# Where a mixture-of-experts stage gets its weights' high and low parts: made in the stage, or made in the attention before it and kept in DRAM

## The diff under test

In each pair of the attention, SyncE loads one expert's raw weights in two halves of 608 columns into the left part of `wraw`, which is free after this pair's split. ScalarE casts a half to the high part at the end of units 1 and 3, GpSimd subtracts it in place for the low part, and SyncE stores both to a DRAM tensor. The load of the next pair's weights waits for these stores. The expert stage asks for all eight experts' parts at its start (1216 KB each), without waits, and the splitting there is gone.

```diff
+        WH = WX // 2
+        staged = t["wraw"][:, 0:3 * WH]
+        wx_low = (staged[:, 0:WH], staged[:, 2 * WH:3 * WH])
+        wx_hi = staged[:, WH:2 * WH].bitcast(F32R)
...
+                def split_expert(it):
+                    for half in range(2):
+                        sp.dma_start(wx_low[half], d["wx"][bass.ds(it, 1), :, half * WH:(half + 1) * WH].rearrange(
+                            "a p n -> (a p) n")).then_inc(wx_loaded[half], 16)
+                    for half in range(2):
+                        parts = t["wx_dram"][bass.ds(it, 1), :, :, half * WH:(half + 1) * WH].rearrange("e p a n -> (e p) a n")
+                        sp.wait_ge(wx_split, it * 2 + (half + 1))
+                        sp.dma_start(parts[:, 0, :], wx_hi.bitcast(F32)).then_inc(wx_stored, 16)
+                        sp.dma_start(parts[:, 1, :], wx_low[half]).then_inc(wx_stored, 16)
...
                     sp.wait_ge(w_ready[2], it + 1)
+                    split_expert(it)
+                    sp.wait_ge(wx_stored, it * 64 + 64)
                     sp.dma_start(wraw[:, :, :], d["w1p"][bass.ds(it + 1, 1)].rearrange("a p k n -> (a p) k n")
...
+                def high_half(half, it):
+                    act.wait_ge(wx_loaded[half], it * 16 + 16)
+                    if half:
+                        act.wait_ge(wx_stored, it * 64 + 32)
+                    nc.scalar.copy(wx_hi, wx_low[half]).then_inc(wx_high, 1)
...
                         gate_of(u, it)
+                        if u in (1, 3):
+                            high_half(u // 2, it)
...
+                def low_half(half, it):
+                    pool.wait_ge(wx_high, it * 2 + (half + 1))
+                    nc.gpsimd.tensor_tensor(wx_low[half].bitcast(F32R), wx_low[half], wx_hi.bitcast(F32), ALU.subtract
+                                            ).then_inc(wx_split, 1)
...
+                        if u in (1, 3):
+                            low_half(u // 2, it)
...
                 for e in range(E):
-                    if e == 1:
-                        sp.wait_ge(s_low, FS)
-                    if e >= 2:
-                        wait_lows(sp, e - 2)
-                    sp.dma_start(xraws[e % 2], d["wx"][e]).then_inc(raw_loaded[e % 2], 16)
+                    sp.dma_start(wx[:, :, e, :].bitcast(F32), t["wx_dram"][e]).then_inc(wx_loaded, 16)
...
-                for e in range(E):
-                    wait_lows(pe, e)
+                pe.wait_ge(wx_loaded, 16 * E)
...
-                def w_higher(e):
-                    act.wait_ge(raw_loaded[e % 2], (e // 2 + 1) * 16)
-                    nc.scalar.copy(wx[:, 0, e, :], xraws[e % 2]).then_inc(w_high, 1)
...
-                            act.wait_ge(w_vector, E)
+                            act.wait_ge(s_low, FS)
...
-                def w_lower(e):
-                    dve.wait_ge(w_high, e + 1)
-                    nc.vector.tensor_tensor(wx[:, 1, e, :], xraws[e % 2], wx[:, 0, e, :].bitcast(F32), ALU.subtract
-                                            ).then_inc(w_vector, 1)
```

More of the change, by code:

```diff
@@ L1365, in attention1_stage @@
         empty_set, emptied_rows = n.sem("empty_set"), n.sem("emptied_rows")
+        wx_loaded, wx_high, wx_split, wx_stored = n.sems("wx_loaded", 2), n.sem("wx_high"), n.sem("wx_split"), n.sem("wx_stored")
         def bank(task):
@@ L1439, in _ @@
                 sp.wait_ge(w_ready[2], PAIRS)
+                split_expert(PAIRS - 1)
+                sp.wait_ge(wx_stored, PAIRS * 64)
                 for i in range(2):
@@ L2260, in experts_stage @@
         wx = n.sb("wx", [P, 2, E, WX], F32R)
-        xraw = n.sb("xraw", [P, WX], F32)
         spare_r = t["wop"][:, :, :, :].rearrange("p a k n -> p (a k n)")
@@ L2280, in experts_stage @@
         LATE = FS * (B - 1)
-        xraws = (xraw[:, :], raw[:, 0:WX])
         rows_dram = t["rows_dram"].rearrange("(b p) n -> b p n", p=P)
@@ L2285, in experts_stage @@
         s_high, s_low = n.sem("s_high"), n.sem("s_low")
-        raw_loaded, w_high, w_vector = n.sems("raw_loaded", 2), n.sem("w_high"), n.sem("w_vector")
+        wx_loaded = n.sem("wx_loaded")
         g_made, u_made = n.sem("g_made"), n.sem("u_made")
@@ L2304, in wsh @@
             return w_first[:, a, :] if f == 0 else (w_second, w_third)[a][:, :]
-        def wait_lows(eng, e):
-            eng.wait_ge(w_vector, e + 1)
         def turned_rows(j, part):
@@ L2597, in _ @@
                 weigh(0)
-                w_higher(0)
                 silu(0)
@@ L2607, in _ @@
                 weigh(1)
-                w_higher(1)
                 norm_ht(2)
@@ L2617, in _ @@
                 norm_high(3)
-                w_higher(2)
                 weigh(2)
@@ L2621, in _ @@
                 high(2)
-                w_higher(3)
                 copy_logits(3)
@@ L2625, in _ @@
                 silu(3)
-                w_higher(4)
-                w_higher(5)
                 weigh(3)
@@ L2632, in _ @@
                 high(4)
-                w_higher(6)
                 silu(5)
-                w_higher(7)
                 high(5)
@@ L2770, in _ @@
                 lower(1)
-                w_lower(0)
                 hide(2)
-                w_lower(1)
                 choose(2)
@@ L2778, in _ @@
                 lower(2)
-                w_lower(2)
-                w_lower(3)
                 output(0)
@@ L2786, in _ @@
                 lower(3)
-                w_lower(4)
-                w_lower(5)
                 hide(4)
@@ L2794, in _ @@
                 lower(5)
-                w_lower(6)
-                w_lower(7)
                 output(2)
@@ L2911, in build @@
             "y_dram": nc.dram_tensor("expert_results", ((2 + E) * B * S, D), F32, kind="Internal").ap(),
+            "wx_dram": nc.dram_tensor("expert_weight_parts", (E, P, 2, WX), F32, kind="Internal").ap(),
             "decay_dram": nc.dram_tensor("decay_masks", [H1, P, S], F32, kind="Internal").ap(),
```

## The program it belongs to

```python
logits = jnp.einsum('th,eh->te', x, gate_w)
topk_w, topk_idx = lax.top_k(jax.nn.softmax(logits, -1), 2)
topk_w = topk_w / (topk_w.sum(-1, keepdims=True) + 1e-20)
cw = jnp.zeros((T, 8)).at[jnp.arange(T)[:, None], topk_idx].add(topk_w)
def body(acc, ew):
    w1e, w2e, cwe = ew                      # 256 x 352, 176 x 256
    g, u = jnp.split(x @ w1e, 2, axis=-1)
    return acc + cwe[:, None] * (jax.nn.silu(g) * u @ w2e), None
moe, _ = lax.scan(body, jnp.zeros_like(x), (w1, w2, cw.T))
out = moe + shared
```

## The kernel as it stood

| | before |
|---|---|
| median of runs, us | 1176.97 |
| the profiled execution's span, us | 1168.4 |
| TensorE matmuls busy | 1062.5 us (91%) |
| VectorE busy | 919.3 us (79%) |
| ScalarE busy | 734.3 us (63%) |
| GpSimd busy | 334.3 us (29%) |
| expert stage's first work / first tile turned, us from the start | 986.0 / 1050.3 |
| moved by the DMA engines | 72.16 MB |
| a pair's weights, 1024 KB, from issue to landing | 5.8 us |

### One profiled run, no edit

One profiled execution on the slowest core, in us unless ns is written; L12 is line 12 of the kernel. 1 busy time (PEld: TensorE's weight loads), 2 busy tenths in 40 slices (PEclk: granted clock), 3 DMA queues, 4 the chain that ended last, 5 costly groups with the idle time before them and its releaser, 6 DMA issues. The chain is left out here.

```text
span 1168.4 us, 21636 instructions
## 1 busy us (share of the span) xinstructions
PE 1062.5 (91%) x7268; PEld 909.7 (78%) x7268; DVE 919.3 (79%) x1860; ACT 734.3 (63%) x1390; POOL 334.3 (29%) x346
## 2 busy tenths in 40 slices
PE   5979787778999999999999999999999998869994
PEld 4645555556888899899899989989988986659993
DVE  6787889857778778778778778778778787987775
ACT  5577686766666666666666666666666654635650
POOL 3375545443311111101101111110111134753440
PEclk9699798988999999999999999999999998989997
DMA  7110000109704004004004004004001000454436
GB/s 280 68 46 14 12 9 15 41 2 103 120 1 128 10 10 118 9 9 118 9 9 118 9 9 118 9 9 118 9 9 38 1 1 22 134 183 117 122 93 224
DMA packets 62325, 72.16 MB, mean 62 GB/s; under 512 B 21841, under 2 KB 49617, under 8 KB 61234
## 3 DMA queue, kind: packets, MB, share of 16 engines
q1 hardware_dynamic: 58850, 61.90, 20.8%
q0 software_dynamic: 3408, 9.39, 2.1%
HBM read 36.39 MB, written 32.78 MB: 59 GB/s over the span
## 5 line engine op out<-in xcount | busy, mean ns | idle before, releaser
L1475 PE MATMUL all_psum<-all_h_parts,attn_wp 128*128 128x512 f32 x1140 | 297.5, 396 | 0.0
L1647 ACT CAST attn_pp<-attn_p 128x512 fp32r<-128x512 f32 (+3 forms) x256 | 117.4, 459 | 198.0 <-DVE attn_p L1746 196.0
L1475 PEld LDWEIGHTS all_psum<-all_h_parts,attn_wp 128*128 128x128 f32 x1140 | 209.8, 189 | 39.7
L1885 POOL TENSOR_TENSOR all_gate<-all_gate,attn_sq 128x512 f32<-128x512 f32 x64 | 84.8, 1325 | 503.9 <-ACT attn_sq L1658 503.8
L1727 DVE TENSOR_TENSOR attn_pp<-attn_p,attn_pp 128x512 fp32r<-128x512 f32 (+3 forms) x256 | 198.1, 774 | 6.5 <-ACT attn_pp L1647 6.5
L1554 PE MATMUL all_psum<-attn_qkp 128*128 128x512 f32 (+3 forms) x768 | 164.8, 323 | 3.7 <-DVE attn_qkp L1727 3.7
L1501 PE MATMUL all_psum<-attn_pp,attn_vp 128*128 128x512 f32 (+3 forms) x768 | 163.8, 322 | 1.0 <-DVE attn_pp L1727 0.5
L1501 PEld LDWEIGHTS all_psum<-attn_pp,attn_vp 128*128 128x128 f32 x768 | 129.4, 189 | 21.6 <-issue 1.2
L1554 PEld LDWEIGHTS all_psum<-attn_qkp 128*128 128x128 f32 x768 | 124.8, 190 | 12.5 <-issue 4.3
L1746 DVE TENSOR_TENSOR attn_p<-all_psum,attn_mask 128x512 f32<-128x512 f32 (+3 forms) x256 | 123.7, 483 | 2.0 <-PE all_psum L1554 0.8
L1003 DVE TENSOR_REDUCE front_top<-all_psum 128x2 f32<-128x256 f32 (+3 forms) x128 | 100.7, 816 | 25.5 <-PE all_psum L650 25.4
(11 more groups left out here) (374 smaller groups left out, 1825.0 us busy)
## 6 DMA issues: line engine op xcount, KB each, us to landing
expert_rows<-attn_empty SPq DMA_DIRECT2D x8, 2080.0 KB, 11.3
all_wraw<-in_w1p SPq DMA_DIRECT2D x8, 1024.0 KB, 5.8
all_yacc<-expert_rows SPq DMA_DIRECT2D x39, 130.5 KB, 2.3
attn_mask<-decay_masks SPq DMA_DIRECT2D x16, 256.0 KB, 2.7
experts_wx<-expert_results SPq DMA_DIRECT2D x6, 512.0 KB, 7.9
experts_xraw<-in_wx SPq DMA_DIRECT2D x4, 608.0 KB, 4.2
all_wraw<-in_wx SPq DMA_DIRECT2D x4, 608.0 KB, 5.2
all_x<-in_x SPq DMA_DIRECT2D x4, 512.0 KB, 7.3
```

The source lines that it names most:

```text
L1475: last = nc.tensor.matmul(out, wp[:, a, k, col:col + P], hh[:, c, k, b * S:(b + 1) * S], start=(m == 0), stop=(m == 5))
L1647: nc.scalar.copy(pp[:, u % 2, 0, cols], p[:, cols]).then_inc(p_hi, 1)
L1885: nc.gpsimd.tensor_tensor(cols, cols, sq[:, h, :], ALU.add).then_inc(summed, 1)
```

## On the chip

New time over old: 1.008, so slower.

The changed kernel took 1186.78 us (median of four runs, 1181.9 to 1190.58), the kernel before 1177.08 us beside it: a ratio of 1.008, interval 1.006 to 1.0099. It is slower by some 9.7 us; 1173.5 us had been forecast. The profiled execution has a span of 1188.8 us. It is the slowest of the four (1190.58 us), and the first profile of the kernel before (1168.4 us) is shorter than the median run time suggests, so the 20 us between the two profiles overstate the difference; what follows compares stretches.

The account below looks back on a forecast made before the run. It took TensorE to bound the attention and the later of two chains, TensorE's down projections or GpSimd's scatters, the expert stage up to its first turned tile. Sum: 1177.0 minus 4 plus 0.5, about 1173.5 us, between 1167.5 and 1179.5.

Parts of the forecast that it names:

- ScalarE and GpSimd have room in the attention for the casts and subtractions: Second attention, TensorE busy throughout: per pair two ScalarE casts of about 0.6 us and two GpSimd subtractions of 1.5 us fit.
- The loads and stores of parts fit into a pair of 86 us: Attention: these transfers and the later load of the next pair's weights fit in each pair; attention 0 to 1 us longer.
- The expert stage gets 3 to 4 us shorter: Expert stage: dropping eight casts and eight subtractions, mostly off the path, brings the first turned tile 3 to 4 us earlier.
- GpSimd's scatters are nearly fixed: Expert stage: 32 scatters, back to back until 1043.25 before the row loads, lose only subtraction stretching, 2 to 3 us.
- the later of two chains decides: Before the first turned tile: TensorE's down projections with VectorE's gating lose 3 to 5 us, GpSimd's scatters 2 to 3.
- The rival: 10 MB asked for at once crowd out the rest: Expert stage's start: loads crowd scatters and instruction loads, first tile some 8 us later, 1184 us; slower by over 0.5%: 0.13.
- the forecast's 40 to 58 us: Expert stage: time for the 10 MB of parts to load, from 1 MB landing in 5.8 us; in before 1046.

## Afterwards

### Why the prediction was wrong

The main cause of the measured time: in the first pair of heads, and only there, ScalarE stands 12.6 us on the load of the first half of an expert's weights, TensorE runs dry for 8.7 us behind it and then has half its clock for some 6 us, and the first pair takes 112.6 us instead of 100.7. With only that pair's two half splits moved from the ends of units 1 and 3 to those of 3 and 4, the pair takes 100.7 us and the kernel 1173.74 us, a ratio to the kernel before of 0.9975 (0.9955 to 0.9996), against 1.008 (1.006 to 1.0099) with the change as it was. The load is late for two reasons that add up. SyncE issues it at 295.4 us, after 24.4 us of issuing eight transfers of 2048 single numbers each and after 2 MB of zeros; and it then takes 12.8 us to land, where the median of the 16 is 3.6 us. With the single numbers written at the end of the attention, the halves are issued from 273.4 us on and land at most 12.4 us later, before ScalarE comes to them at 295.7 us, and the kernel takes 1174.95 us. The 11.9 us lost here, less some 2.4 us that the rest of the change wins, make 9.5 us, next to the 9.7 us measured.

Point by point:

- *ScalarE and GpSimd have room in the attention for the casts and subtractions.* Right. The casts took 0.69 us for the 0.6 forecast, the subtractions 1.51 for 1.5. Pairs two to seven took 517.0 us in both kernels, and with the first pair's wait taken out and the expert stage put back as it was, the kernel takes 1.0001 (0.9992 to 1.001) of the time before. This holds for the work itself, and not for the moment at which ScalarE is made to wait for its input.
- *The loads and stores of parts fit into a pair of 86 us, so 0 to 1 us for the attention.* This is the step that failed. It was judged from two units in the middle of the attention, and the attention took 11.9 us more in its first pair and 0.3 us in the other seven. A wait put into an in-order engine has to be met in the worst iteration. The row was there to see in the profile before: that kernel's pair weights, loaded from the same place in SyncE's order, were issued at 295.6 us in the first pair and took 16.1 us to land, where the median of all pairs is 5.9. It cost nothing then, as the first cast from them starts at 344.3 us; the change put in their place a load that is needed at once.
- *The expert stage gets 3 to 4 us shorter.* Right in direction; the size is not told apart from the noise. With the wait taken out, the whole kernel is 2.4 us under the kernel before, between 0.5 and 5.3 us by the interval. With the wait left in, the kernel without the splitting took 1185.29 us beside 1188.65 us of the one with it. Single profiles don't settle it: from the stage's start to the first turned tile four with the split there took 64.3, 69.8, 70.8 and 72.2 us, and four without it 66.7 to 68.6. By the means that is 1.3 us less, and 2.9 us if the 64.3 us are left out. Those are the first profile of the kernel before, on which the sum was built, and it was an unusually short one.
- *GpSimd's scatters are nearly fixed and lose 2 to 3 us, and the later of two chains decides.* The order of the two chains held, the rest did not. The scatters were forecast back to back, but without the splitting they wait some 11 us in all for slots, and the row loads behind them start as late as before: 63.0 us after the stage's start in the mean of four profiles, against 63.2 us in four with the splitting. VectorE waits 8.2 to 9.6 us for TensorE's ranks without the splitting, and 0, 3.8, 4.1 and 4.7 us with it, so a part of the time that VectorE no longer spends on splitting is spent on waiting. This is not the cause of the scatters' waits, as one kernel with the splitting has 3.8 us of the one and 11.3 us of the other. Why the ranks come late was not found.
- *The rival: 10 MB asked for at once crowd out the rest.* It did not happen. With the loads issued over 41 us the kernel took 1185.29 us, with the first pair's wait of 11.9 us still there, and the stage as long to its first row load (63.2 against 62.9 us). With the parts not loaded at all, and the weights split in the stage as before, the kernel took 1188.65 us.

The forecast had the right engines, and named a rival that would have made it slower, but in the wrong stage. Without the one wait the kernel takes 1173.74 us, next to the 1173.5 us forecast. That they are so close is in part luck: the kernel before took 1176.1 us beside it and not 1177.0, 2.4 us came off and not 3.5, and in the profiles 1.2 us of that are in the last pair, where the forecast had nothing.

### What to carry to other kernels

Work that is free in the steady state can be dear in the first iteration, when the queue that feeds it still works off the setup. Before putting a wait into an in-order engine, look up when the transfer in that place of the queue is issued and lands in the first iteration (the maximum, not the median), and give that iteration a later place. A second profile of the unchanged kernel tells which stretches vary by as much as the effect that one hopes for: here 64.3 and 70.8 us for one stretch, where 3 to 4 us were to be won.

### What the runs showed of the hardware

Single numbers are dear to write. The transfers around that time, in the changed kernel (DMA view of 285 to 315 us; KB each, median us to landing):

```profile
expert_rows<-attn_empty SPq DMA_DIRECT2D x1, 2080.0 KB, 14.9
all_wraw<-in_wx SPq DMA_DIRECT2D x2, 304.0 KB, 11.1
...
expert_rows<-attn_no_token SPq DMA_DIRECT2D x3, 8.0 KB, 10.6
```

A transfer of 8 KB in 4-byte pieces took 10.6 us to land and some 3 us of SyncE to issue, and from 285 to 295 us, while such transfers ran, the DMA engines were some 90% busy or more at 2 to 5 GB/s. The Trainium skill, in "DMA: Bandwidth & Descriptors", Specifications, puts the least size for full rate at 512 B. This trace agrees as far as 4-byte pieces go; sizes near 512 B were not tried.

A load is late when much was given to its queue just before. The halves of 304 KB landed in 3.6 us as a rule. In the first pair they took up to 12.8 us, and up to 12.4 us behind 4 MB of zeros alone, with the single numbers written elsewhere. The Trainium skill, in "DMA: Bandwidth & Descriptors", Queues, rings and completion order, says that each DMA engine takes a ring's descriptors in the ring's order. The late landings fit that, but no run shows the order itself.

The 10 MB of parts came in faster than the forecast's 40 to 58 us. DMA view of 1003 to 1033 us, changed kernel (packets, MB, share of 16 engines):

```profile
DMA packets 2773, 11.58 MB, mean 386 GB/s; under 512 B 336, under 2 KB 336, under 8 KB 2771
...
q1 hardware_dynamic: 2147, 9.82, 80.1%
q0 software_dynamic: 624, 1.74, 15.3%
```

With pieces of up to 4864 bytes (1216 numbers of 4 bytes) the two queues together held 386 GB/s over 30 us, and the scatters went on beside them.

An idle TensorE can lose its clock. After the 8.7 us of idle time the granted clock was 0.50 for some 6 us, and a group of twelve matmuls took 2.93 us instead of 1.57. After 1.96 us of idle time in the last pair it fell to 0.75 in a stretch of 5 us of the kernel before, and after 1.95 us it stayed at 1.00 in a kernel with the new attention and no wait in its first pair.
